# A graph layer with routed experts: storing SP's row list after the normalised rows, and storing five of their seven parts before the edge list is loaded

### Which function is being tuned?

```python
xn = layernorm(x)                                  # 6250 x 256
neigh_sum = segment_sum(xn[col], row, N)           # gather by edge, add by node: the first pass
deg = segment_sum(ones, row, N)
H = relu(xn @ W_root + neigh_sum / max(deg, 1) @ W_neigh + b)
gg = segment_sum(abs(H[row] - H[col]) ** 2, row, N) / max(deg, 1)   # the second pass
x = x + tanh(gg)
x = x + experts(layernorm(x))                      # top 2 of 6, three layers each
```

### What does the change do?

Two edits. SP's store of its list of row places (`sp_list`) now waits until all seven parts of `xn_table` have landed; before, it was issued as soon as VectorE had made the list. And parts 3 and 4 of the normalised rows, which came behind the load of the edge list in SP's order, now come ahead of it, as parts 0 to 2 do; parts 5 and 6 stay behind it.

```diff
         BY_SCALE = (0, 1, 2, 3, 4)
-        XN_EARLY = (0, 1, 2)
+        XN_EARLY = (0, 1, 2, 3, 4)
...
         def sp_first_pass(e):
             e.wait_ge(s_cols, 1)
+            e.wait_ge(s_xnout, 16 * NCH)
             e.dma_start(sp_list.rearrange("j p -> p j"), sp_cols[:, :], allow_slow_non_contiguous=True).then_inc(s_sprow, 16)
             e.wait_ge(s_sprow, 16)
-            e.wait_ge(s_xnout, 16 * NCH)
             e.wait_ge(s_one, 1)
             sp_pass(e, 0, range(SPT))
```

### What does the profiler show before the change?

One profiled execution on the slowest core, in us unless ns is written; L12 is line 12 of the kernel. 1 busy time (PEld: TensorE's weight loads), 2 busy tenths in 40 slices (PEclk: granted clock), 3 DMA queues, 4 the chain that ended last, 5 costly groups with the idle time before them and its releaser, 6 DMA issues.

```text
span 3111.4 us, 42118 instructions
## 1 busy us (share of the span) xinstructions
PE 2482.5 (80%) x8562; PEld 1283.4 (41%) x8562; DVE 1992.5 (64%) x5224; ACT 912.0 (29%) x2533; POOL 2133.3 (69%) x2191
## 2 busy tenths in 40 slices
PE   5554677887878878879788888888888887898995
PEld 3443344443444434436323222222222222687995
DVE  8999555455555455455576767676777777566654
ACT  4689000000000000003333333333333334455553
POOL 4377577777777777778777777777777773224566
PEclk7555577778777776777999999999999999999998
DMA  0212433333333333332533333333333334343555
GB/s 29 84 4 40 128 107 106 106 105 107 105 107 106 106 106 105 105 105 89 180 106 106 106 105 106 105 105 112 104 106 104 105 104 130 101 129 120 152 151 152
DMA packets 176057, 329.74 MB, mean 106 GB/s; under 512 B 45745, under 2 KB 112509, under 8 KB 175811
## 3 DMA queue, kind: packets, MB, share of 16 engines
q0 software_dynamic: 103296, 257.55, 29.4%
q1 hardware_dynamic: 72515, 69.51, 6.9%
HBM read 284.40 MB, written 42.12 MB: 105 GB/s over the span
## 4 chain that ended last, share of the span: by engine, by line
PE 31%; POOL 23%; DMA 17%; issue 14%; DVE 13%; DVEq 2%; ACT 1%; SPq 0%; POOLq 0%; ACTq 0%
POOL arena L1087 23%; PE ps L1121 14%; DMA arena<-xn_table,graph 11%; PE ps L1942 7%; DMA arena<-h_table,graph 4%; DVE big L1157 4%; PE ps L1916 3%; DVE big L861 2%; PE ps L1247 2%; DVEq L1130 1%; PE ps L1176 1%; DVE arena L853 1%; PE ps L1894 1%; PE ps L1178 1%; DVE arena L857 1%
## 5 line engine op out<-in xcount | busy, mean ns | idle before, releaser
L1121 PE MATMUL ps<-arena,graph 128*128 128x258 f32 (+1 forms) x3512 | 1699.2, 591 | 397.2 <-DMA arena<-xn_table,graph 178.8
L1157 DVE TENSOR_TENSOR big<-ps,big 128x258 f32 (+1 forms) x1756 | 981.3, 559 | 571.0 <-PE ps L1121 559.2
L1121 PEld LDWEIGHTS ps<-arena,graph 128*128 128x128 f32 x3512 | 639.5, 219 | 1443.1 <-DMA arena<-h_table,graph 747.2
L1087 POOL DMA_INDIRECT arena<-xn_table,graph x872 | 827.9, 949 | 287.9 <-issue 152.8
L1087 POOL DMA_INDIRECT arena<-h_table,graph x872 | 837.0, 960 | 268.5 <-issue 232.0
L1150 DVE TENSOR_SCALAR graph<-iota,graph 128x128 f32<-128x128 f32 x1756 | 520.1, 296 | 304.5 <-PE ps L1121 261.0
L1102 ACT ACTIVATE arena<-arena 128x256 f32<-128x256 f32 x878 | 362.5, 416 | 741.5 <-DMA arena<-h_table,graph 730.1
L1185 ACT ACTIVATE late<-ps 128x256 f32<-128x256 f32 x49 | 18.8, 384 | 923.4 <-PE ps L1166 923.4
L1526 POOL DMA_INDIRECT arena<-xn_table,node x118 | 122.9, 1042 | 232.8 <-PE ps L1894 134.5
L602 PE MATMUL ps<-big,arena 128*128 128x128 f16 x832 | 97.0, 305 | 86.9 <-ACT big L639 86.9
L549 POOL DMA_INDIRECT edge_list<-big x64 | 114.6, 1791 | 67.0 <-issue 51.1
(11 more groups left out here) (289 smaller groups left out, 1856.7 us busy)
## 6 DMA issues: line engine op xcount, KB each, us to landing
y_table<-big SPq DMA_DIRECT2D x57, 256.0 KB, 2.4
arena<-xn_table,graph POOLq DMA_INDIRECT x872, 2.8
arena<-h_table,graph POOLq DMA_INDIRECT x872, 2.8
arena<-xn_table SPq DMA_DIRECT2D x768, 1.0 KB
arena<-h_table SPq DMA_DIRECT2D x768, 1.0 KB
xn_table<-node SPq DMA_DIRECT2D x7, 896.0 KB, 5.0
h_table<-node SPq DMA_DIRECT2D x7, 896.0 KB, 4.1
node<-in_x SPq DMA_DIRECT2D x1, 6144.0 KB
```

Of the source, the lines that this page charges most:

```text
L1087: e.indirect_dma_start(out=row, out_offset=None, in_=table, in_offset=bass.IndirectOffsetOnAxis(ap=idx[:, k:k + 1], axis=0)).then_inc(s_ro ...
L1121: e.matmul(out_, hot[:, k % HOTS, :], moving, start=True, stop=True).then_inc(s_sum[i], 1)
L1157: e.tensor_tensor(block, ps[a % BANKS][:, 0:width], block, ALU.add).then_inc(s_add[i], 1)
```

### What were the times without the change?

| | before |
|---|---|
| time, median of 3 runs | 3112.14 us (3111.22 to 3115.06) |
| profiled execution: time / span | 3113.14 us / 3111.4 us |
| mean granted TensorE clock | 0.843 of full speed |
| busy share PE / VectorE / ScalarE / GpSimd | 80% / 64% / 29% / 69% |
| chain that ended last, by line | GpSimd's gather L1087 23%, TensorE L1121 14%, DMA of the first pass's rows 11% |
| stores of `xn_table` (L921) | 7 of 896 KB, 5.0 us from issue to landing in the median |
| first gather of the first pass starts | 333.95 us |

### What did the forecast say?

The rows' store bounds the first gather, then GpSimd's 1.25 us gathers the pass. Load at 315.0, 6.5 us data, 1.7 start-up, 1.5 completion: landed 324.7, first gather 325.5 instead of 333.95, 8.4 us saved: 3104 us, range 3100 to 3109.

### What happened to the run time?

New time over old: 0.9964, so close to no change.

| | before | after |
|---|---|---|
| time, median of 7 runs each | 3113.07 us (3109.9 to 3115.06) | 3102.21 us (3101.66 to 3105.85) |
| ratio after to before | | 0.9964, 95% interval 0.9953 to 0.9976 |
| profiled execution: time / span | 3113.14 / 3111.4 us | 3101.98 / 3100.3 us |
| first gather of the first pass | 333.95 us | 324.44 us |

The kernel became 10.9 us faster by the medians, 0.36%. The line of GpSimd's gathers shows where the time was gained: count, shortest, median and longest issue in ns, first and last start in us. First the kernel before, then the kernel after.

A forecast was written before the change was run, and what follows sets the result against it.

The forecast's parts named there:

- The idle stretch before the gathers: Before the first gather: engines idle 6.7 us until rows land at 333.1, put down to the list's 768 four-byte writes.
- The change puts it behind: In SP's order: the list's store, issued at 321.94 before, comes behind the rows and no longer holds up their completion.
- The delay of the edge list: Parts stored beside the last scatter-adds push the edge list's load back, at most 2.6 us for one part; 2 taken.
- the forecast's strongest rival: Parts ahead delay scatter and edge list 5.2 us, idle tail stays: first gather about 335, time about 3113; no own chance.
- Landing: End of the rows' store: completion 1.5 us, in a sum that has the rows landed at 324.7.
- just doesn't bind: Before the first gather: VectorE's preparation slips from 322.0 to 324 and doesn't set the first gather's start.
- Sixteen row buffers hide that: At the first pass's start: VectorE's first one-hot tiles slip from 331.15 to about 333, hidden by sixteen row buffers.
- Kept to the end: Through the pass: GpSimd issues a gather every 1.25 us and the pass follows, so an earlier first gather stays gained.

### Why was the prediction right, and where its steps were off?

The forecast was 3104 us, 8.4 us saved by a first gather at 325.5 us instead of 333.95. The time was 3102.2, 10.9 us below that of before, with the first gather at 324.44. A second comparison of the same two kernels, on another chip, gave 6.2 us by the medians; that the forecast lies between the two is as near as these times can tell.

**The main cause of the gain.** The first gather starts 9.5 us earlier because two more of the seven parts of normalised rows are stored before the edge list is loaded. This has two effects: less data is left to write behind the edge list, and the last rows have landed, near 322.6 us, before SP's list of row places is stored, at 323.5. The rows landed 10.5 us earlier (322.6 instead of 333.1). Of that about 4.3 us are data that ends earlier (near 322.1 instead of 326.4), and the larger part, about 6.2 us, is the idle stretch between the last data and the landing, which shrank from 6.7 to about 0.5 us. About 1 us of the 10.5 is lost again, since VectorE's preparation now comes last. With those two parts moved and nothing else the first gather started at 324.86 and the kernel took 0.9975 of the time before (0.9963 to 0.9987); with both edits it took 0.9964 (0.9953 to 0.9976) in one comparison and 0.9978 (0.9968 to 0.9989) in another.

**The idle stretch before the gathers** was read rightly: the forecast put it down to the store of SP's list in single words of 4 bytes. With the list's store moved behind the rows and nothing else, the rows landed at 326.1 instead of 333.1 us, with the data ending at about the same moment, and the kernel took 0.9980 of the time before (0.9969 to 0.9992). With the list written in pieces of 24 bytes at its old place they landed at 328.2, and the kernel took 0.9986 (0.9977 to 0.9996).

**"The change puts it behind"** was the step that was off, without harm to the sum: the forecast let SP's new order of waits put the list's store behind the rows. That order does hold the list's store back when four parts are still in flight, and is then worth 7.0 us in the first gather. But with five parts ahead, SP waits for VectorE's list 0.8 us longer than for the rows, so the order has nothing left to do. The two edits remove the same wait: in the first gather the order alone was worth 7.0 us and the parts alone 9.1, and both together 9.5 in one trace and 8.9 in another.

**The delay of the edge list**, by the parts that are now stored beside the last scatter-adds, was set at 2 us. Its load was issued 0.7 us later (313.66 instead of 312.99): the last scatter-add took 3.85 us to land instead of 2.87, and was issued 0.3 us sooner. With the load's own flight the delay at TensorE was 1.5 us (318.05 instead of 316.53), far from the 5.2 us that the forecast's strongest rival wanted. Landing was set at 1.5 us behind the last data and is about 0.5 us where nothing holds it up. So the rows came at 322.6, not at 324.7.

**VectorE's preparation "just doesn't bind"** was wrong by a microsecond: it ended at 323.53 and released the first gather. Without it there would have been another 0.9 us or so to gain, an estimate from the rows' landing at 322.6 and this moment. That the first gather came within 1.1 us of the forecast is in part luck: the rows came 2.1 us sooner than reckoned, and VectorE, which the forecast left out of the sum, took half of that back.

**"Sixteen row buffers hide that"** held, and had more to hide than was foreseen. The list's stall hasn't gone; it has moved onto the first gathers, which took 10.46 us to TensorE's first matmul, 334.94 us against 336.79 before. GpSimd issued a gather every 1.25 us meanwhile, and TensorE caught up: from the first gather to the last the first pass took 1090.0 us, against 1092.6 before, where no early gather was late. With the list held back until 32 tiles were done, which moves the stall to 372 us, the kernel took 0.9977 of the time before, beside 0.9975 for the five parts ahead alone.

**"Kept to the end"** held: the span was 11.1 us shorter, 9.5 of it from the start. The rest lies within the spread of the runs and wasn't looked into. In the other comparisons the first gather came 4.9 to 9.1 us earlier, and the kernels took 4.4 to 7.8 us less by their ratios.

**What stays open** is why a store in single words holds up what is in flight. The DMA engines weren't busy with it: the words of the list were moved within about a microsecond, and the completions came 6 us and more after that. Twice as many words (1536) held the rows up no longer, to 333.2 us, so here the stall doesn't grow with their number. The store in pieces of 24 bytes, which didn't stall, had larger pieces, fewer of them (128) and another order in DRAM; these weren't told apart. The Trainium skill, "DMA: Bandwidth & Descriptors", section "Queues, rings and completion order", says that a DMA's increment of its semaphore lands only after every earlier write of the same DMA engine, across its queues. The traces agree as to the first gathers, which came after the list's store on another queue: TensorE's first matmul on their rows started 0.2 us after SP's wait for the list had ended, at 334.94 and 334.73 us in the changed kernel, and likewise with either edit alone (337.78 and 337.59, 336.31 and 336.11). That their data too came slowly meanwhile, the rule doesn't say. For the rows, which were issued ahead of the list on the same queue, that rule alone would not give the 7 us that moving the list took away.

### What carries over to other kernels?

When data has stopped moving and its completion still comes microseconds later, look for a small store in single words issued in that stretch, and lay its target out so that each partition writes one contiguous piece. Two edits that each remove the same wait don't add up: look which wait ends last with one of them in place before counting the other. A stall that falls on transfers with enough buffers ahead cost nothing measurable here, so where such a store stands matters more than that it is slow.

### What did the runs show of the hardware?

- A store of 3 KB to DRAM in 768 words of 4 bytes took 9.3 to 12.3 us from its issue until SP could go on, wherever it stood, and 1536 words took 13.0 in a single run; as 128 pieces of 24 bytes it took 4.9, with rows of another store still in flight ahead of it.
- The words themselves were moved within about a microsecond (324.1 to 325.2 us in the changed kernel); SP could go on at 334.73.
- While that completion was outstanding, all transfers together came to about 33 GB/s instead of about 105, for 8 us (slices from 372 to 380 us of the kernel that held the list back).
- Without it, the landing of 0.9 MB stores to DRAM came about 0.5 us after the last data; with it 6.7 us after.
